# A four-layer attention and expert kernel: shared statistics for the first norms, an earlier table load, keys stored once, and new scheduling weights

### What is the reference?

```python
x = L0_attn_x                                    # (2, 1024, 128)
x = x + attn(_layernorm(x), ...)                 # _layernorm: (x - m) / sqrt(v + 1e-5)
x = x + ffn(_layernorm(x), ...)

def attn(h, ...):                                # 4 layers, 16 heads of 8
    for l in range(4):
        xn = _ln(h, ln1_w[l], ln1_b[l])          # (x - m) * rsqrt(v + 1e-6) * w + b
        q, k, v = xn @ Wq.T + bq, xn @ Wk.T + bk, xn @ Wv.T + bv      # split into heads
        rel = einsum('bhqd,ld->bhql', q + u, sines_and_cosines)
        scores = (q @ k.T + _rel_shift(rel)) * 8 ** -0.5              # causal mask, softmax
        h = h + (softmax(scores) @ v) @ Wo.T + bo
        h = h + gelu(_ln(h, ln2_w[l], ln2_b[l]) @ W1.T + b1) @ W2.T + b2
    return h

def ffn(x, ...):                                 # router over 8 experts, the best 2, and a shared one
    gates = top_2(softmax(x @ w_router.T))
    acc = gelu(x @ Ws1.T + bs1) @ Ws2.T + bs2 + sum_e gates[e] * (gelu(x @ W1[e].T + b1[e]) @ W2[e].T + b2[e])
    return acc / sqrt(1 + 2 / 8)
```

### Which lines change?

Blocks 1 and 2 of the first layer now do as block 0 does: VectorE takes one set of statistics of the input and a first guess of both inverse roots; the Newton steps for both roots are done by GpSimd, and so is the centring for the layer's norm and, later, that of h for the outer norm. Each block has tiles and a semaphore of its own. The load of the rest of the rotation table is placed after the other tables and no longer after the load of block 0. The two float16 parts of the keys are written once to scratch, and the load reads them twice. The stores of the queries are cut up in other groups. In the scheduler the durations and dependencies follow, PE's slack goes from 300 to 200, and the SOONER numbers are all new.

```diff
+def shares_norm(a):
+    return 0 < a < NB
...
-SLACK = {"pe": 300, "act": 200, "dve": 300, "pool": 300, "sp": 300}
+SLACK = {"pe": 200, "act": 200, "dve": 300, "pool": 300, "sp": 300}
-SOONER = {("act", "a"): 20084, ("act", "b2"): 988, ("act", "copy"): -7718, ("act", "d"): -554,
...
+SOONER = {("act", "a"): -14502, ("act", "b2"): -7816, ("act", "copy"): 14006, ("act", "d"): -947,
...
-            add("dve", ("x", b), n * 720 + 2000, ("sp", ("table",)), ("dve", ("x", 1) if b == 2 else ("x_centre",)))
+            add("dve", ("x", b), n * 410 + 540, ("sp", ("table",)))
+            add("pool", ("x_centre", b), n * 800, ("pool", ("a", b, "centre")))
     for name, n in ((("rot",), 1), (("wd", 0), 5), (("late",), 9), (("wa", 1), 2), (("wd", 1), 5)):
-        add("sp", name, n * ISSUE, ("sp", ("load", 0, 1)))
+        add("sp", name, n * ISSUE, ("sp", ("table",) if name == ("rot",) else ("load", 0, 1)))
...
-                for i in range(2):
-                    sp.dma_start(k_scratch[k][2 * i:2 * i + 2].rearrange("r c t -> c r t"),
-                                 split_k[:, i:i + 1, 0:width].broadcast_to((P, 2, width))).then_inc(split_out, 16)
+                sp.dma_start(k_scratch[k].rearrange("a c t -> c a t"), split_k[:, :, 0:width]).then_inc(split_out, 16)
...
-            for slot, src in ((2, parts), (0, parts[:, 0:2, :]), (6, parts[:, 2:3, :])):
...
+            for slots, src in ((slice(1, 3), parts[:, 0:2, :]), (slice(3, 6), parts[:, 1:4, :]), (slice(0, 7, 6), parts[:, 0:3:2, :])):
+                sp.dma_start(out[:, slots, :], src).then_inc(split_out, 16)
...
                 sp.dma_start(dst.rearrange("p s m t -> p (s m t)")[:, h0 * width:h1 * width],
-                             src[:, (half * HH + h0) * width:(half * HH + h1) * width]).then_inc(arrived, 16)
+                             src.unsqueeze(0).broadcast_to((2, *src.shape))).then_inc(arrived, 16)
...
+            if name == "newton" and shares_norm(k):
+                newton_steps(pool, nc.gpsimd, ln_shared[k], 1 - 2 * n, 2 * n, x_root[:, k])
...
+        def shared_statistics(dve, chain, tiles, stat, moments, root):
+            n = len(tiles)
+            for i, t in enumerate(tiles):
+                nc.vector.bn_stats(stat[:, i, :], h[:, t, :]).then_inc(chain, 1)
+            dve.wait_ge(chain, n)
+            for i in range(n):
+                nc.vector.bn_aggr(moments[:, i, :], stat[:, i, :]).then_inc(chain, 1)
+            dve.wait_ge(chain, 2 * n)
+            both_roots(chain, root, moments[:, 0:n, 1], n)
+            dve.wait_ge(chain, 2 * n + 2)
+            first_guess(chain, root, n)
...
+        def shared_centre(pool, b):
+            t0, n = BLOCKS_OF[0][b]
+            pool.wait_ge(ln_shared[b], shared_ops(b))
+            pool.wait_ge(a_normed, b + 1)
             for i in range(n):
+                last = centre(nc.gpsimd, h[:, t0 + i, :], h[:, t0 + i, :], x_moments[:, b], x_root[:, b], i)
+            last.then_inc(ln_shared[b], 1)
...
-            statistics(dve, ln_x, base, list(range(t0, t0 + n)), a_stat, a_moments, a_root, EPS_OUT)
-            short_newton_steps(dve, ln_x, base, n, a_root)
...
-            for i in range(n):
-                centre(nc.vector, h[:, t0 + i, :], h[:, t0 + i, :], a_moments, a_root, i).then_inc(ln_x, 1)
```

More of the change, by code:

```diff
@@ L45 @@
 ROWS = SHIFT + 2
-Q_SLOTS, K_SLOTS = 7, 4
+Q_SLOTS, K_SLOTS, PARTS = 7, 4, 2
 TABLE_SCALE = 4.0
@@ L271 @@
 TRANSFERS = ("first", "table", "rot", "late", "wa", "wd", "we", "store", "load", "shift")
-SLACK = {"pe": 300, "act": 200, "dve": 300, "pool": 300, "sp": 300}
-SOONER = {("act", "a"): 20084, ("act", "b2"): 988, ("act", "copy"): -7718, ("act", "d"): -554,
[L277 to L280, removed]
[3 rows of a table removed]
[L284 to L287, removed]
+SLACK = {"pe": 200, "act": 200, "dve": 300, "pool": 300, "sp": 300}
+SOONER = {("act", "a"): -14502, ("act", "b2"): -7816, ("act", "copy"): 14006, ("act", "d"): -947,
+          ("act", "exp"): -14701, ("act", "gates"): 31282, ("act", "gelu"): 7647, ("act", "high"): -38224,
+          ("act", "score"): -34373, ("act", "x2"): 6283, ("dve", "a"): -814, ("dve", "choose"): 4287,
+          ("dve", "context"): 9633, ("dve", "d"): -8525, ("dve", "down"): 2086, ("dve", "input"): -5950,
+          ("dve", "logits"): 18203, ("dve", "max"): -16706, ("dve", "router"): -143, ("dve", "top"): -32513,
[4 rows of a table added]
+          ("pool", "mask"): 21637, ("pool", "x_centre"): -2087, ("sp", "first"): -16487,
+          ("sp", "late"): -13225, ("sp", "load"): -9623, ("sp", "out"): 1801, ("sp", "rot"): 176,
+          ("sp", "shift"): 2659, ("sp", "store"): -81819, ("sp", "table"): -2827, ("sp", "wd"): -12845,
+          ("sp", "we"): -255}
 class Stage:
@@ L307, in lag @@
         if self.name[0] in TRANSFERS:
-            return 30 if other.name[0] in TRANSFERS and other.name[0] != "load" and self.name[0] != "shift" \
-                else LANDING.get(self.name[0], 1500)
+            in_turn = other.name[0] in TRANSFERS and (self.name[0], other.name[0]) not in (("store", "load"), ("shift", "shift"))
+            return 30 if in_turn else LANDING.get(self.name[0], 1500)
         if self.engine == other.engine:
@@ L391, in ring_time @@
 def ring_time(name):
[L393 to L396, removed]
+    if name[0] == "store":
+        if name[2] == "k":
+            return PARTS * len(block_tiles(name[1])) * P * 1.1
+        return (Q_SLOTS if not in_haste(name[1]) else 4 if name[2] == "q" else 3) * query_columns(name[1]) * 1.1
+    if name[0] == "load":
+        slots = Q_SLOTS * has_queries(name[1]) * query_columns(name[1]) + K_SLOTS * len(block_tiles(name[1])) * P
+        return slots * 1.42 * ((HH - HM if name[2] else HM) / HH if in_haste(name[1]) else 1)
     return {"shift": 50, "we": 1500, "wd": 2500, "wa": 1000, "late": 4500, "rot": 1500}.get(name[0], 0)
@@ L405, in a_stages @@
     selected = own and ("dve", ("a", k, "select"))
-    if k:
+    if k and not shares_norm(k):
         add("dve", ("a", k, "stats"), n * 410 + 360 + 1500 * a_short(k),
-            *[("dve", ("d", j, "down")) for j in steps_before(k)], l == 0 and ("dve", ("x", NB - 1)),
-            (a_centred_by(before), ("a", before, "centre")))
+            *[("dve", ("d", j, "down")) for j in steps_before(k)], (a_centred_by(before), ("a", before, "centre")))
     if leads:
@@ L416, in a_stages @@
     if not a_short(k):
-        add("pool", ("a", k, "newton"), NEWTON * 4 * 280, ("dve", ("a", k, "stats")))
+        add("pool", ("a", k, "newton"), NEWTON * 4 * 280, ("dve", ("x", k) if shares_norm(k) else ("a", k, "stats")))
     add(a_centred_by(k), ("a", k, "centre"), n * (290 if a_centred_by(k) == "dve" else 800),
@@ L444, in a_stages @@
             ("dve", ("a", k, "rel")) if what == "rel" else ("act", ("a", k, what)),
-            k and ("sp", ("store", before, "k")), k and has_queries(before) and ("sp", ("store", before, "q")))
+            k and ("sp", ("store", before, "k")), k and has_queries(before) and ("sp", ("store", before, "q")),
+            k and in_haste(before) and ("sp", ("store", before, "rel")))
         add(engine, ("low", k, what), 200 + (1.9 if engine == "pool" else 1.05) * columns, ("act", ("high", k, what)))
[L447 to L451, removed]
+    if has_queries(k) and in_haste(k):
+        add("sp", ("store", k, "q"), 2 * ISSUE, ("pool", ("low", k, "q")), k and ("sp", ("store", before, "k")))
+        add("sp", ("store", k, "rel"), 2 * ISSUE, (low_engine(k, "rel"), ("low", k, "rel")), ("sp", ("store", k, "q")))
+    elif has_queries(k):
+        add("sp", ("store", k, "q"), 3 * ISSUE, ("pool", ("low", k, "q")), (low_engine(k, "rel"), ("low", k, "rel")),
+            ("sp", ("store", before, "k")))
+    add("sp", ("store", k, "k"), ISSUE, (low_engine(k, "k"), ("low", k, "k")),
+        k and ("sp", ("store", before, "k")), has_queries(k) and not in_haste(k) and ("sp", ("store", k, "q")))
     free = freed_by(k)
@@ L454, in a_stages @@
         last = ("sp", ("load", k, 0)) if half else k and ("sp", ("load", before, int(in_haste(before))))
-        add("sp", ("load", k, half), HALVES * (1 + has_queries(k)) * 450, ("sp", ("store", k, "k")), has_queries(k) and ("sp", ("store", k, "q")), last,
+        add("sp", ("load", k, half), HALVES * (1 + has_queries(k)) * 450, ("sp", ("store", k, "k")), has_queries(k) and ("sp", ("store", k, "q")),
+            in_haste(k) and ("sp", ("store", k, "rel")), last,
             free is not None and ("pe", last_score(free)))
@@ L517, in d_stages @@
     add("pool", ("d", k, "row1"), 200 + 2.1 * width, ("sp", ("wd", l)), k and ("pool", ("d", before, "row1")),
-        k == 0 and ("dve", ("x_centre",)),
+        ("dve", ("x_centre",)) if k == 0 else k < NB and ("pool", ("x_centre", k)),
         ("dve", ("a", proj_of(k), "select")) if is_own(k) else (a_centred_by(proj_of(k)), ("a", proj_of(k), "centre")))
@@ L700 @@
     A_LN[_k] = _n
-    _n += ln_ops(len(block_tiles(_k)), a_short(_k))
```

(99 more changed lines are left out.)

### What did one profiled run look like?

The page is one execution under the profiler, slowest core; times in us unless marked ns, Lnnn a source line. Parts: engine busy times, 40 slices in busy tenths (PEclk is TensorE's granted clock), DMA queues, the critical chain, the costliest instruction groups (busy, mean ns, idle before and its releaser), DMA issues. The chain is left out here.

```text
span 577.9 us, 15518 instructions; the slowest of 8 cores (571.5 to 577.9 us)
## 1 busy us (share of the span) xinstructions
PE 491.4 (85%) x5812; PEld 267.1 (46%) x5812; DVE 444.9 (77%) x1194; ACT 391.2 (68%) x688; POOL 184.2 (32%) x429
## 2 busy tenths in 40 slices
PE   1446888899999998999899989999999668998987
PEld 0233344353454444535345445444354444555887
DVE  6727898979987968997997898999974658973531
ACT  1221673678789687868788789777689535668873
POOL 0153331606344354443452363514227400020000
PEclk9856697999999999899999999999999986999998
DMA  7497503001340312220160052221000221100000
GB/s 174 122 217 196 139 3 89 2 2 38 103 102 2 99 44 54 86 70 1 38 188 17 3 139 56 78 58 39 2 3 1 82 61 45 28 3 3 1 6 5
DMA packets 33086, 34.68 MB, mean 60 GB/s; under 512 B 8125, under 2 KB 27366, under 8 KB 32598
## 3 DMA queue, kind: packets, MB, share of 16 engines
q1 hardware_dynamic: 33014, 33.71, 22.5%
HBM read 23.20 MB, written 10.29 MB: 58 GB/s over the span
## 5 line engine op out<-in xcount | busy, mean ns | idle before, releaser
L1367 DVE TENSOR_REDUCE top<-banks 128x1 f32<-128x512 f32 (+2 forms) x496 | 284.2, 627 | 23.2 <-PE banks L1342 15.7
L1454 ACT ACTIVATE probs<-banks 128x512 f32<-128x512 f32 (+4 forms) x403 | 249.9, 684 | 74.3 <-PE banks L1423 43.6
L1482 PE MATMUL bank_pv<-probs,values 128*18 128x256 f32 (+2 forms) x2304 | 148.8, 353 | 2.3 <-POOL probs L1461 1.9
L1461 POOL TENSOR_SCALAR_AFFINE_SELECT probs<-probs 128x512 f32<-128x512 f32 x96 | 60.8, 638 | 177.0 <-ACT probs L1454 176.8
L1335 PE MATMUL banks<-k_first,q_stack 56*128 56x512 f16 (+3 forms) x416 | 72.4, 367 | 12.2 <-DVE top L1367 6.8
L1423 PE MATMUL banks<-q_stack,k_first 58*128 58x256 f16 (+3 forms) x704 | 70.6, 277 | 11.7 <-DMA q_stack<-neg_top 5.0
L1482 PEld LDWEIGHTS bank_pv<-probs,values 128*18 128x18 f32 x2304 | 50.2, 97 | 48.2 <-issue 27.0
L1335 PEld LDWEIGHTS banks<-k_first,q_stack 56*128 56x128 f16 x416 | 19.6, 95 | 61.6 <-issue 24.9
L1423 PEld LDWEIGHTS banks<-q_stack,k_first 58*128 58x128 f16 x704 | 25.8, 95 | 47.1 <-ACT probs L1454 15.0
L1164 POOL TENSOR_TENSOR split_q<-work,split_q 128x256 f16<-128x256 f32 (+2 forms) x20 | 15.7, 784 | 68.3 <-ACT split_q L1127 68.2
L1342 PE MATMUL banks<-ident,mask_b 64*128 64x64 bf16 (+1 forms) x576 | 36.4, 204 | 0.0
(11 more groups left out here) (158 smaller groups left out, 694.8 us busy)
## 6 DMA issues: line engine op xcount, KB each, us to landing
we<-in_we SPq DMA_DIRECT2D x9, 512.0 KB, 3.6
q_scratch<-split_q SPq DMA_DIRECT2D x11, 256.0 KB, 2.7
q_stack<-q_scratch SPq DMA_DIRECT2D x12, 224.0 KB
k_scratch<-split_k SPq DMA_DIRECT2D x8, 256.0 KB, 2.8
w<-in_wd SPq DMA_DIRECT2D x8, 256.0 KB, 5.3
k_scratch<-split_k SPq DMA_DIRECT2D x16, 128.0 KB, 2.0
q_stack<-q_scratch SPq DMA_DIRECT2D x4, 448.0 KB
k_first<-k_scratch SPq DMA_DIRECT2D x6, 256.0 KB
```

Source lines behind the costliest of these rows:

```text
L1367: nc.vector.reduce_max(dst[:, half * HM + heads[0]:half * HM + heads[0] + len(heads), qt], bank_of("max", q, i)[:, 0:len(heads) * n].rearr ...
L1454: last = nc.scalar.activation(dst, src, ACT.Exp, scale=exp_scale)
L1461: nc.gpsimd.affine_select(out=tile, in_=tile, compare_op=ALU.is_ge, fill=0.0, base=0, pattern=[[0, G], [1, P]], channel_multiplier=-1).the ...
L1482: last = nc.tensor.matmul(bank_pv[r % len(bank_pv)][32 * g:32 * g + 2 * V_COLS, first + lo:first + hi], values[:, par, x, s // 2 * G + g, ...
```

### How long did it take before?

| | before |
|---|---|
| median of 3 runs | 578.78 us (577.86 to 580.04) |
| the profiled execution | 579.78 us; span of its slowest core 577.9 us |
| PE busy | 491.4 us (85%) |
| DVE busy | 444.9 us (77%) |
| ACT busy | 391.2 us (68%) |
| POOL busy | 184.2 us (32%) |
| DMA | 34.68 MB, mean 60 GB/s |
| the cores' spans | 571.5 to 577.9 us, granted clock 0.935 to 0.952 |

### Faster or slower?

Run time went up by 7.3%.

| | before | after |
|---|---|---|
| median | 579.19 us (577.86 to 580.04, 4 runs) | 621.40 us (619.40 to 622.82, 4 runs) |
| ratio | | 1.0729, 95% interval 1.0685 to 1.0772 |
| span of the slowest core | 577.9 us | 620.8 us |
| PE busy | 491.4 us | 501.9 us |
| granted clock, mean of the cores | 0.935 to 0.952 | 0.899 to 0.921 |

A forecast was written before the change was run, and what follows sets the result against it. The prediction took TensorE (PE) to bound the kernel nearly throughout: 578.8 us less 8.8 us, a start 9 to 12 us sooner with 2 us left off, gives 570 us, 8 times in 10 between 562 and 579 us.

The forecast's parts named there:

- Keys stored once: Key stores to scratch: writing keys once saves DMA writes that few matmuls wait for; counted as nothing.
- The start: Before the first long run of row maxima at 47.96 us: maxima begin 9 to 12 us sooner, 8.8 us off the total.
- the idle stretch ahead of block 0's load: While block 0's rows are stored and loaded: both projections, at 33 to 38 and 41 to 46 us, fall into it.
- the wait for the rotation table: VectorE in the start: its 6.2 us wait, which holds back the row maxima, goes as the table is asked for sooner.
- the first row maxima: VectorE's first long run of row maxima: starts at 36 to 39 us instead of 47.96 us, still after block 0's load.
- a longer low clock: Deduction from the start's gain: 2 us for this, GpSimd's second centring and a new order of work together.
- the rest is bound by PE: After the start, PE busy 448 of 498 us from 80 us on: most of the start's gain reaches the end.
- The strongest way to the other side: After the start: new urgencies and slack reorder four engines, PE idle grows from 50 to 62 us, giving 583 us; slower 0.11.

The follow-up runs named there:

- the gap between the pairs: The kernel before with an unused pair of slots between the two stored key pairs, keys still written twice: 636.92 us, ratio 1.0999.

### Why was the prediction wrong?

The main cause: the change gave the key load a source of 2 copies of 16 rows, and such a transfer ran over two of the core's 16 DMA engines. In the changed kernel the DMA share was 0.12 to 0.15 at 52 to 60 GB/s while mostly keys were on the way, the loads of a layer's first block stood in the chain that ended last with 12.7 to 15.6 us each, and PE waited 32.9 us for key loads in all, against 0.7 us before. With each such load written as two plain ones of 16 rows and nothing else changed, the kernel took 568.02 instead of 621.40 us. With only the outermost two brought into the kernel before, without storing less or reading anything twice, it took 636.92 instead of 579.78 us, with 14 small packets fewer for each key load, as 2 engines in place of 16 would give if each adds one.

The Trainium skill states the rule in "DMA: Bandwidth & Descriptors": the section "Rules for kernel authors" says that an outermost dimension of fewer than 16, a leading broadcast of c copies for one, confines the transfer to at most c engines, and the section "Why a DMA increments its semaphore by 16 and not by 1" adds that the dimensions count as the instruction carries them. This case agrees with both: 0.12 to 0.16 where two engines would be 0.125, and no cost (579.65 us) where the two was joined away to 32 rows.

Point by point:

- "Keys stored once save DMA writes that few matmuls wait for, and I count nothing for them." This is the step that failed. On the stores it was right: keys written once or twice gave 568.02 and 567.85 us. But the same edit rewrote the load, and the sum had no term for that. It is worth 621.4 - 568.0 = 53.4 us.
- Where the 53.4 us lie: between the changed kernel and the one with plain loads the profiled spans differ by 620.8 - 565.9 = 54.9 us. PE's busy time for the same matmuls is 501.9 against 485.6 us, 16.3 us more, at a granted clock of 0.901 against 0.949; its idle time is 118.9 against 80.3 us, 38.6 us more. The idle time is the key loads (32.9 against 2.7 us), the small rows of negated maxima asked for after them (15.5 against 5.5 us), and the gap ahead of the first matmul on loaded keys (6.8 against 0.4 us); that is 46.6 us more, and the other waits are 8.0 us less.
- The start was to give 8.8 us: the projections of blocks 1 and 2 move into the idle stretch ahead of block 0's load, the wait for the rotation table goes, and the first row maxima run from 36 to 39 us instead of 47.96. In the changed kernel they did start at 36.36 us, inside that forecast, but the key load then took the lead away: 44.1 us of busy time by 80 us, against 43.4 before. In the kernel with plain loads the wait of 6.2 us for the rotation table is gone and the first row maxima run from 31.6 us, sooner than forecast. Only block 1's projection fell into the idle stretch (from 25.6 us); block 2's ran from 34.3 to 39.2 us, behind GpSimd's centring. By 80 us PE had 50.5 us of busy time behind it (7.18 + 12.10 + 12.25 + 19.01), against 43.4 us before (7.13 + 5.82 + 12.49 + 18.00): 7.1 us ahead. So the mechanism was right for one of the two projections and for the table, and the size was close.
- The forecast took 2 us off, in part for a longer low clock. With plain loads it went the other way: the granted clock was 0.74 instead of 0.58 from 20 to 40 us and 0.96 instead of 0.81 from 60 to 80 us, and the whole kernel's matmuls took 485.6 instead of 491.4 us. Of the 577.9 - 565.9 = 12.0 us between the spans, 5.8 us are this shorter busy time. Without it the gain would have been below the 8.8 us forecast, so that it came out above is in part luck.
- "As the rest is bound by PE, most of that reaches the end." True only with the new urgencies. With the keys written twice and loaded plainly, the kernel took 567.85 us with them and 589.78 us with the old ones, though the start was as quick. Of the gain of 11 us neither part makes any alone: the new urgencies in the kernel before cost 6.6 us, the other parts without them cost 10.5 us.
- The strongest way to the other side was named as the new order of work, at 583 us. That was the wrong rival: the slow kernel and the one of 567.85 us share their order. The idle time of PE behind the start did grow as that sentence feared, from 50.0 to 83.2 us, but from waits for DMA: brought into the kernel before, with the old order of work, the same key load cost as much (53 us). By its own terms the sum is 570 + 12 = 582 us, not 583.
- The forecast of 570 us is nearly that of the change without the fault in the load (567.9 us), by no merit of the step that failed; as a forecast of this change it missed by 51 us, outside its range of 562 to 579 us.

### What carries over to other kernels?

When an edit turns a copy into a broadcast or regroups rows, read the outermost dimension of both sides of the transfer before counting the bytes: here a load with an outermost two cost 53 us in 568, while the bytes it saved were worth nothing. The sign of it in a profile is a DMA share that stays low and flat (0.12 to 0.16 here, near 2 of 16) while a transfer is waited for, and a count of small packets that falls by 14 for each such transfer; splitting the load into one plain transfer for each copy kept the single store and removed the cost. Price an edit of a store together with its load, and don't try scheduling weights and the stages they were made for apart: each alone made this kernel slower, together they made it 11 us faster.

### What did the runs show of the hardware that was not expected?

- A slow transfer on two engines delayed small ones asked for after it. With the keys stored once in the kernel before, PE waited 27.0 us for the rows of negated maxima (1 to 4 KB a transfer) and 12.6 us for keys. With the gap between the pairs it waited 31.7 and 13.2 us, and rows asked for right behind a key load landed 14.15 us later. In the kernel before, the waits were 5.0 and 0.7 us.
- The waits also cost clock: in the changed kernel PE stood still from 165.9 to 172.07 us, the granted clock fell from 1.00 to 0.50 (of the two levels, from 2.4 to 1.2 GHz), and over the whole kernel the same matmuls took 501.9 us of PE's time, against 485.6 us with plain key loads.
- A repeat inside the source, behind an outermost 128, did no harm: the key stores before (128 rows, each sent twice) landed in 1.9 to 3.8 us. So it is not the repeat, nor a pattern that can't be joined, that made the loads slow.
